# Graph attention: the reciprocals of the probability sums move from VectorE to GpSimd

## The edit

VectorE no longer takes the reciprocals. GpSimd waits for the exponential itself, raises the two sums of a step to the power of minus one, waits for that result (`link`), and multiplies as before. The constant column of minus ones is set once at the start.

```diff
@@ -128,6 +128,7 @@
         minus_half = sb("minus_half", [P, TPP])
+        minus_one = sb("minus_one", [P, 2])
@@ -245,7 +246,7 @@
-        b_lr, b_e, b_exp, b_rec, b_norm = (sem("b_" + n) for n in "lr e exp rec norm".split())
+        b_lr, b_e, b_exp, b_norm = (sem("b_" + n) for n in "lr e exp norm".split())
@@ -1389,10 +1390,6 @@
                 for k in range(GN + 10):
                     if k % 16 == 12 and k // 16 < 3:
                         split_rows(k // 16 + 1)
-                    n = k - 2
-                    if 0 <= n < GN:
-                        dve.wait_ge(b_exp, n + 1)
-                        dve.reciprocal(sum_b[:, n % 4, :], sum_b[:, n % 4, :]).then_inc(b_rec, 1)
                     if k in (0, 16):
                         gat_mask(k // 16)
                     if k < GN:
@@ -1834,6 +1831,7 @@
             pool.memset(minus_half[:], -0.5)
+            pool.memset(minus_one[:], -1.0)
@@ -1868,7 +1866,8 @@
             for k in range(GN + 3):
                 n = k - 2
                 if 0 <= n < GN:
-                    pool.wait_ge(b_rec, n + 1)
+                    pool.wait_ge(b_exp, n + 1)
+                    link(pool.tensor_tensor(sum_b[:, n % 4, :], sum_b[:, n % 4, :], minus_one[:], ALU.pow))
                     for s in range(2):
                         w = pb[:, n % 4, s * S:(s + 1) * S]
                         last = pool.tensor_scalar(w, w, sum_b[:, n % 4, s:s + 1], 1.0, ALU.mult, ALU.mult)
```

## The program it belongs to

```python
def gat_layer(x, adj, W, a_self, a_neigh, b):
    feat = jnp.einsum('nf,hfo->hno', x, W)
    attn_self = jnp.einsum('hno,ho->hn', feat, a_self)
    attn_neigh = jnp.einsum('hno,ho->hn', feat, a_neigh)
    e = attn_self[:, :, None] + attn_neigh[:, None, :]
    e = jax.nn.leaky_relu(e, LRELU_ALPHA)
    e = e + MASK_VAL * (1.0 - adj)[None, :, :]
    alpha = jax.nn.softmax(e, axis=-1)
    out = jnp.einsum('hnm,hmo->hno', alpha, feat) + b[:, None, :]
    out = jnp.transpose(out, (1, 0, 2)).reshape(out.shape[1], -1)
    return jax.nn.elu(out)
...
x = _layernorm(x + _L0_attn_ref(...))     # linear attention
x = _layernorm(x + _L0_xattn_ref(...))    # the graph attention
x = _layernorm(x + _L0_ffn_ref(...))      # ternary feed-forward
x = _layernorm(x + _L1_attn_ref(...))     # causal attention
x = _layernorm(x + _L1_xattn_ref(...))    # latent cross attention
x = _layernorm(x + _L1_ffn_ref(...))      # mixture of experts
```

## Baseline

| | |
|---|---|
| median of 3 runs | 675.33 us (674.71 to 678.29) |
| the profiled execution, its own time | 672.36 us |
| its span | 670.6 us |
| mean granted TensorE clock of the profiled execution | 0.969 |
| busy: PE, DVE, ACT, POOL | 600.8, 489.3, 394.6, 273.4 us |
| busy share of the span | 90%, 73%, 59%, 41% |

### Profiler output for the unedited kernel

One profiled execution on the slowest core, in us unless ns is written; L12 is line 12 of the kernel. 1 busy time (PEld: TensorE's weight loads), 2 busy tenths in 40 slices (PEclk: granted clock), 3 DMA queues, 4 the chain that ended last, 5 costly groups with the idle time before them and its releaser, 6 DMA issues.

```text
span 670.6 us, 13412 instructions
## 1 busy us (share of the span) xinstructions
PE 600.8 (90%) x4374; PEld 477.8 (71%) x4374; DVE 489.3 (73%) x1523; ACT 394.6 (59%) x1176; POOL 273.4 (41%) x467
## 2 busy tenths in 40 slices
PE   6978978999879997888878798999999999999994
PEld 2557655788756774656666677888777888888883
DVE  1567999977996785687877587878787675555556
ACT  1437677887865347988987555655555654333221
POOL 1404555655650202555784653443555223222002
PEclk9989788999999998999989899999999999999997
DMA  8700000721012004000000000000001111000001
GB/s 234 258 1 2 0 1 2 216 68 65 0 46 113 1 2 188 1 1 1 1 1 2 1 1 2 1 1 1 2 2 48 48 48 48 0 1 1 1 0 64
DMA packets 7691, 24.83 MB, mean 37 GB/s; under 512 B 2142, under 2 KB 3102, under 8 KB 7006
## 3 DMA queue, kind: packets, MB, share of 16 engines
q1 hardware_dynamic: 7621, 23.97, 11.1%
HBM read 22.92 MB, written 1.05 MB: 36 GB/s over the span
## 4 chain that ended last, share of the span: by engine, by line
PE 63%; DVE 18%; ACT 10%; issue 6%; POOL 2%; DMA 1%; DVEq 0%; POOLq 0%; SPq 0%; ACTq 0%
PE bank L907 12%; PE bank L360 9%; PE bank L920 6%; PE bank L834 4%; PE bank L794 3%; PE bank L810 3%; PE bank L850 3%; DVE A L1404 2%; ACT A L1153 2%; PE bank L400 2%; PE bank L579 2%; PE bank L526 2%; PE bank L661 2%; DVE A L1413 2%; PE bank L392 2%
## 5 line engine op out<-in xcount | busy, mean ns | idle before, releaser
L360 PE MATMUL bank<-ident,A 128*128 128x128 f32 x864 | 123.4, 281 | 22.7 <-POOL A L1874 10.5
L360 PEld LDWEIGHTS bank<-ident,A 128*128 128x128 f32 x864 | 98.0, 144 | 41.7 <-POOL A L1874 17.7
L1874 POOL TENSOR_SCALAR A<-A 128x256 f32<-128x256 f32 x128 | 83.4, 662 | 62.3 <-DVE A L1395 60.6
L1175 ACT ACTIVATE A<-bank,A 128x256 f32<-128x256 f32 x128 | 58.9, 472 | 52.3 <-DVE A L1653 52.3
L1893 POOL TENSOR_SCALAR A<-A 128x256 f32<-128x256 f32 x128 | 59.0, 479 | 70.6 <-DVE A L1647 70.5
L1893 POOL TENSOR_SCALAR A<-A,sum_d 128x128 f32<-128x128 f32 (+1 forms) x128 | 57.7, 469 | 52.5 <-DVE sum_d L1613 52.4
L907 PE MATMUL bank<-RF 128*128 128x512 f32 x288 | 67.7, 390 | 0.0
L1028 ACT ACTIVATE A<-A 128x256 f32<-128x256 f32 x128 | 63.5, 501 | 0.3 <-DVE A L1404 0.3
L907 PEld LDWEIGHTS bank<-RF 128*128 128x128 f32 x288 | 53.3, 188 | 10.6
L1741 DVE TENSOR_TENSOR A<-A,bank 128x512 f32<-128x512 f32 x32 | 21.9, 688 | 52.9 <-ACT A L1227 28.0
L1227 ACT ACTIVATE A<-bank 128x512 f32<-128x512 f32 x32 | 19.0, 598 | 69.8 <-PE bank L907 69.8
(11 more groups left out here) (185 smaller groups left out, 1474.3 us busy)
## 6 DMA issues: line engine op xcount, KB each, us to landing
MW<-moe_dram SPq DMA_DIRECT2D x8, 768.0 KB, 4.3
MW<-ffn_dram SPq DMA_DIRECT2D x3, 768.0 KB, 17.7
MW<-m_q_dram SPq DMA_DIRECT2D x2, 1024.0 KB, 7.3
MW<-m_o_dram SPq DMA_DIRECT2D x1, 2048.0 KB, 8.5
MW<-m_kcq_dram SPq DMA_DIRECT2D x2, 768.0 KB, 7.1
XT<-x_t_dram SPq DMA_DIRECT2D x2, 512.0 KB, 5.6
X<-x_dram SPq DMA_DIRECT2D x1, 1024.0 KB, 14.9
WEa<-c_sel_dram SPq DMA_DIRECT2D x1, 832.0 KB
```

The lines of the kernel that those rows point to most:

```text
L360: return pe.transpose(dst, src, ident[:])
L1175: last = act.activation(pe_[:, n % 6, s * S:(s + 1) * S], bank[n % 3][:, s * S:(s + 1) * S], ACT.Exp, bias=nmax_e[:, n % 6, s:s + 1], accu ...
L1874: last = pool.tensor_scalar(w, w, sum_b[:, n % 4, s:s + 1], 1.0, ALU.mult, ALU.mult)
```

## Measured

New time over old: 1.005, so close to no change.

The changed kernel takes 679.84 us (median of 12 runs, 677.83 to 681.13), the kernel before, run beside it, 676.4 us. The ratio is 1.005, 95% interval 1.0027 to 1.0073: slower by about 3.4 us. The profiled execution of the change took 677.83 us at a mean granted clock of 0.960. The traced execution of the kernel before took 672.36 us at 0.969, 4 us less than its median, so the two traces differ by more than the medians do.

A forecast was written before the change was run, and what follows sets the result against it. The prediction took GpSimd, left without slack, to bound the 64 heads of graph attention: 153 us against 142, so 11 us more, less 2 us of relief on VectorE, giving 684 us, range 675 to 697.

The forecast's parts named there:

- its sign: Whole kernel: the change makes it slower, chance 0.78; within 0.5% 0.16, faster by over 0.5% 0.06.
- the time of a head on GpSimd: Graph attention, 64 heads: power, gap and two multiplications sum to about 2.23 us, taken as 2.35, so 153 us against 142.
- upper case: Graph attention on GpSimd: if mask additions stretch powers as they do multiplications, up to 2.6 us a head, 166 us.
- The allowance of 0.12 us a head: Graph attention on GpSimd: added for powers stretched beside mask additions, taking a head from 2.23 to 2.35 us.
- The term that was put at 11 us: GpSimd in graph attention: 64 added powers, each with a wait for its result, lengthen the stage from 142 to 153 us.
- The relief of VectorE: Graph attention: losing 64 reciprocals (10.2 us busy) gains 0.1 us per head in the VectorE-bound third, about 2 us.
- The window read as VectorE-bound: First part of graph attention: VectorE busy 19.73 of 20 us, taken as the third where its relief counts.
- The other side, 673 us: Graph attention: multiplications behind a power keep to 0.93 us, a head costs 1.9 us, GpSimd keeps slack, VectorE's relief counts.

## Looking back

### Why the prediction was right in its sign and wrong in its size

**The main cause.** The change is slower by 3.4 us (679.84 against 676.4) because of the 64 powers that now stand ahead of the multiplications on GpSimd, each 0.75 us and 0.1 us of waiting for its result; the work taken from VectorE gives back only a part. With the powers added and VectorE's reciprocals kept, the kernel took 681.52 us, a ratio to the kernel before of 1.008 (1.005 to 1.0109), about 5.4 us. With the same number of powers put behind the multiplications it took 677.91 us, a ratio of 1.0027 (1.0001 to 1.0054), and none of these 12 executions was as slow as the fastest of the other 12. With the powers taken out of the change and nothing in their place (the probabilities are then multiplied by the sums, which gives another output), it took 677.31 us, 1.0022 (0.9995 to 1.0048), where the change measured beside it took 679.64. With the multiplications of that kernel released behind a mask addition, the ratio was 0.9999 (0.9973 to 1.0026). So the powers cost 2.3 us without the reciprocals on VectorE (with intervals that overlap) and 5.4 us with them.

**How the powers cost is argued and not shown.** The simple account is that each head comes a power later to TensorE's transposes. The starts and ends in the traces don't bear it out for all heads. From the end of its exponential to the end of its multiplications a head took 2.49 us on average in the kernel before, where it waited for a busy VectorE to take the reciprocals, and 2.74 us in the change; only over the last 16 heads is there a clear delay, 3.42 against 2.38 us. With the powers behind the multiplications this time was 2.81 us, at a third of the price, and without powers and reciprocals 1.56 us, with no gain. The transposes also waited less for GpSimd in the change (1.9 us, 10.5 before) and more for VectorE's copies out of PSUM (13.7 us, 4.4 before). The rival is the order of the two engines: with the powers ahead the exponential, and no longer VectorE, releases GpSimd, and the mask additions took 443 ns instead of the 421 with the powers behind. A run with the powers ahead and VectorE still giving the signal is missing.

**The step that failed: the time of a head on GpSimd.** The prediction put it at 2.35 us, 153 us for 64 heads with the two inverse deviations, and so a GpSimd without slack that ends 11 us later (its upper case, 166 us at 2.6 us a head, leaves the deviations out). The trace of the change shows 48.2 us of powers (753 ns each), 74.7 us of multiplications (594 ns each, 1.17 us a pair where 1.29 was taken) and 6.3 us of gaps between them: 129.2 us, or 2.02 us per head. GpSimd still waited 21.1 us for exponentials ahead of the powers, and its last multiplication ended 4.3 us later than in the trace of before (201.98 against 197.72 us). The allowance of 0.12 us a head for powers stretched beside the mask additions was not needed: their median is 707 ns, the longest 1,057. The multiplications became shorter on average (662 to 594 ns), since they met the mask additions less often: 34 of the 64 pairs started within one, where 58 had before, and 27 pairs took less than 0.96 us, where 3 had before. The term that was put at 11 us measured 5.4 us in the run with powers and reciprocals.

**The relief of VectorE, put at 2 us.** In the change it came to 1.9 us (681.52 us with the reciprocals kept, 679.64 without), near the forecast; alone it is nothing. The reason given for it doesn't hold, so the size is luck. The window read as VectorE-bound (19.73 of 20 us busy) was full of work, but the work was not what set the pace: with 10.2 us of reciprocals gone and the mask additions near their old length (427 ns against 419), VectorE waited 14.5 us for exponentials ahead of the mask additions, where it had waited 10.7 us ahead of the reciprocals and 0.1 us ahead of the mask additions, and the kernel was no faster (0.9999). The prediction had seen that the mask addition waits for the same exponential. Why the relief is worth something beside the powers and nothing without them stays open.

**A cost that the prediction did not see from VectorE's side.** It counted that mask additions lengthen the multiplications (1.29 us a pair beside them, 0.93 without), but not that multiplications lengthen VectorE's work. Taking the reciprocals out moved the release of the multiplications from VectorE to the exponential, and the mask additions went from 419 to 478 ns, 7.7 us in all; in the change they take 442 ns. The same work, released while a VectorE instruction was still running, gave 493 ns for a mask addition and 680.34 us; released by a finished half of a mask addition it gave 427 ns and 677.14 us. The two ran on different chips, but the intervals of their ratios lie apart (1.0038 to 1.0097 and 0.9973 to 1.0026), so the way of release costs time. How much of it is the meetings is not shown: released by the exponential, with mask additions of 478 ns, the kernel took 677.31 us. The Trainium skill says on the page "SBUF — State Buffer", in the section "SBUF: two separate sides", that VectorE and GpSimd share a pair of ports as an exclusive lock, which VectorE's instructions with two SBUF inputs need against a GpSimd instruction that reads SBUF, and that whichever starts first holds it for its whole instruction. The traces agree in the main: the mask addition has two SBUF inputs, and in the run with 493 ns one was stretched to 0.61 us while a multiplication that had started before it was still at work, and VectorE's copies out of PSUM kept 681 to 686 ns in all of these runs. Not every meeting stretched it: the mask addition just before, begun during the same multiplication, took its usual 0.42 us, and the multiplication 1.2 us, where undisturbed ones take 0.47.

**The other side, 673 us.** It rested on a head of 1.9 us on GpSimd, on slack kept and on VectorE's relief. The first two came close to true (2.02 us, 21.1 us of slack); the kernel was slower all the same. Slack on average did not tell the price: with the powers ahead and the reciprocals kept, GpSimd waited 25.2 us for exponentials, and the powers cost 5.4 us.

**What stays open.** Applied to the last 16 heads alone the change cost a ratio of 1.0042 (1.0009 to 1.0075), to the first 48 alone 1.0039 (1.0 to 1.0079): from these two runs one can't tell where in the stage the loss is made. In the traces, the stretch in which TensorE is full lost nothing: from the sixth to the twelfth of the 16 products of probabilities and features it took 53.69 us in the first trace of the kernel before and 53.71 and 53.81 us in the two traces of the change. From the twelfth to the last it took 31.06 and 31.04 us before and 34.63 and 34.17 us in the change. From 174 to 212 us both traces of the kernel before had the full clock and both traces of the change 0.87 and 0.91. But the runs without powers, at ratios of 1.0022 and 0.9999, also had 0.91 there, and took 34.05 and 33.85 us from the twelfth product to the last: both traces of the kernel before are short executions (672.36 and 671.68 us), so most of this difference need not be a loss of the change. The loss is not a lower mean clock alone: at a mean clock of 0.962, 13 executions of the kernel before had a median of 676.5 us, and six of the change measured beside them one of 679.8 us.

### What to carry to other kernels

Before work is moved to an engine that looks idle, ask what it stands ahead of: 64 powers cost 5.4 us ahead of the multiplications that the next engine waits for, and 1.8 us behind them, with the engine about as busy either way (the two kernels also differ in what releases the multiplications). Reciprocals taken off an engine that is 99% busy can be worth nothing by themselves when the next instruction there waits for the same signal: 10.2 us of them gone, and the kernel at a ratio of 0.9999 or 1.0022. And a dependency that is removed also removes an order: look at which instructions of VectorE and GpSimd will now start into each other.

### What the runs showed of the hardware

- A power of two columns on GpSimd takes 689 to 1,057 ns (median 707) where VectorE's reciprocal of the same two columns takes 159 ns.
- A signal that VectorE's queue sends without work can come while its instruction before is still at work: GpSimd started 0.13 us into a VectorE instruction of 0.75 us, and in most of the 64 heads within an instruction that stands ahead of the signal. It keeps no order between the two engines' work. With a signal on a finished half of a mask addition, GpSimd started at least 0.1 us behind the end of that half in each of the first 60 heads.
- The time of the kernel before goes with its mean granted TensorE clock: of 35 executions the one at 0.972 took 669.05 us, the one at 0.969 took 671.74, the 13 at 0.962 between 675.5 and 678.4, and those at 0.958 from 679.8 to 680.6. The steps are not strict: those at 0.960 took 678.3 to 681.0 us. Of 24 executions of the change none was above 0.965.
